# Four chained image layers: keeping the LSTM cell in PSUM and summing it by a matmul

## The chip, the cores and the metric

The kernel runs on all 8 NeuronCores of one Trainium2 chip. The batch of 16 images is split, two images per core, and no core talks to another. The metric is the device time of one execution in microseconds, that of the slowest core. TensorE (PE) does the matmuls, VectorE (DVE) and ScalarE (ACT) the elementwise work, GpSimd (POOL) a few adds, and SyncE (SP) issues most DMAs. "Row" below means an image row, which is the free dimension of nearly every operation of the last layer.

## The reference

x has the shape (16, 32, 256, 256). Each of four layers adds its result on the group-normalised x to x. The first is a 3x3 convolution with binarised weights, the second a spectral layer, the third a dynamic depthwise 3x3 convolution. The change touches only the fourth, a row LSTM over a skewed image:

```python
skewed = zeros((b, c, h, 2 * w - 1)).at[:, :, rows[:, None], cols].set(x)   # row r is shifted right by r
i2s = einsum('oc,bchy->bohy', W2, skewed) + b2[None, :, None, None]
xs = moveaxis(i2s[:, :, :, :w], 3, 0)                                       # one column per step, 256 steps
def step(carry, xt):
    pc, ph = carry
    ph_shift = pad(ph, ((0, 0), (0, 0), (1, 0)))[:, :, :-1]
    s2s = einsum('oc,bch->boh', W1_prev, ph_shift) + einsum('oc,bch->boh', W1_cur, ph) + b1[None, :, None]
    g = xt + s2s
    o, f, i = sigmoid(g[:, 0:32]), sigmoid(g[:, 32:64]), sigmoid(g[:, 64:96])
    gg = tanh(g[:, 96:128])
    nc = f * pc + i * gg
    nh = o * tanh(nc)
    return (nc, nh), nh
```

The layer's output is the stack of nh over the steps, and x is added to it. In step t the input of every row r > t is the same zero, so all those rows have the same state; only the first t + 1 rows and one more have to be computed.

## The kernel before, in words

`program` runs two convolution phases with a spectral phase between them and then `lstm_phase`, on which everything below bears. It reads the third layer's result from DRAM, with the normalisation folded into the input weights `wx`, and writes the output.

**Layout.** 64 partitions (`LOW`) hold 2 images x 32 channels of the upper 128 image rows, the other 64 (`HIGH`) those of the lower 128. `img` holds the whole image, loaded by SP in four parts by rows (`PARTS`), each with one DMA for either half. `hid` is a ring of 8 steps of hidden states, once unshifted in `LOW` and once shifted by a row in `HIGH`, so that one matmul over 128 partitions takes both terms. The gates come in two pairs of 64 partitions (`GATES`): k = 0 gives f and i, k = 1 gives o and g. The sigmoids are computed as tanh, with the factors 0.5 folded in.

**Steps and chains.** The live rows `rows(t)` grow by 8 every 8 steps. When a step has more than 48 rows (`ALONE`), which is from step 40 on, they are split at `border(t)` into two chains, c = 0 and c = 1, handled one after the other by every engine; the border moves every 32 steps (`EPOCH`). Chain 1 needs the row above its first, and so chain 0's last hidden state; when the border moves, chain 0 needs chain 1's.

**One chain in one step.** TensorE adds two hidden matmuls, one per k (L1154), to sums in PSUM, which a set of input matmuls (L1141) has begun ahead: these cover four steps at once (`BATCH`), in blocks of up to 32 rows, and those for the next four steps are issued in portions behind the hidden matmuls. ScalarE takes the tanh of both sums (L1176). VectorE forms three products on 64 partitions: fc (L1229), ig (L1232), and the new cell (L1235), where it waits for its own results through a semaphore. ScalarE takes the tanh of the cell (L1181), and VectorE writes the hidden state twice (L1245), with small extra operations in a step before growth (L1251, L1255). Between cell and hidden state VectorE does pieces of the output, 32 rows of four steps each (L1274, L1277), 8 pieces for every four steps, dead rows included.

**Order of work.** All of it is written out by hand: each engine's instructions are issued in program order, and semaphores tie them together. Each chain has semaphores of its own.

**Output.** For the first 12 batches of four steps (`EARLY`) VectorE only halves and GpSimd adds the image (L1307); later VectorE does both. SP stores a chunk of 32 steps (`chunk`, two buffers) as two DMAs of 1 MB (L1089).

## Time and profile before

| | before |
|---|---|
| runs | 1561.78, 1565.35, 1565.44 us |
| median | 1565.35 us |
| profiled execution | 1576.77 us |
| its span, slowest core (core 7) | 1575.0 us |
| spans of the 8 cores | 1558.5 to 1575.0 us |
| mean granted TensorE clock, cores 0 to 3 and 4 to 7 (median) | 0.729 and 0.706 |
| busy in the span: PE, DVE, ACT, POOL | 78%, 63%, 34%, 7% |

The span runs from the first to the last instruction of a core. "Busy" is the share of the span in which an engine had an instruction. A granted clock of 1 is 2.4 GHz and 0.5 is 1.2 GHz. In lists of instructions, a line gives the start, the duration, the engine, the line of the kernel, the operation and what it writes and reads; brackets give the idle time before it and what ended it. PEld is TensorE's weight load, and one fp32 matmul appears as two records.

### The profile page before, as it was taken

The page shows a single profiled execution, that of the slowest core. Times are in us where ns is not written, and L with a number is a line of the kernel's source. Part 1 is how long each engine was busy: PE and PEld are TensorE (multiplying, and loading weights), DVE is VectorE, ACT ScalarE, POOL GpSimd, SP SyncE. Part 2 cuts the span into 40 slices and gives each one's busy share as a digit, 9 for nine tenths or more (in the row PEclk, how much of TensorE's full clock was granted, in tenths as well). Part 3 has the DMA queues.
Part 4 walks back from the last instruction along what each step waited for, and adds up shares of the span by engine and source line. Part 5 has one row for each costly group of instructions (what it writes and reads, how often), then busy time and mean ns, then how long its engine had stood idle before and what let it go on. Part 6 is the DMA issues. An engine that isn't in the chain of part 4 may idle for free.

```text
span 1575.0 us, 18210 instructions; the slowest of 8 cores (1558.5 to 1575.0 us)
## 1 busy us (share of the span) xinstructions
PE 1228.0 (78%) x5832; PEld 872.2 (55%) x5832; DVE 997.6 (63%) x3600; ACT 543.2 (34%) x1712; POOL 115.8 (7%) x169
## 2 busy tenths in 40 slices
PE   0698999571979999924558999999999988876662
PEld 0232333151734443313447899889999987775552
DVE  4345221444736452223558899898898998998995
ACT  0121222314531412212224444444444444444442
POOL 0111110002421112100100000000000000000000
PEclk9987888675779999955555555555555566779995
DMA  9698695789944457669630030300300202202203
GB/s 196 159 258 237 174 324 148 198 201 154 190 110 122 121 134 195 169 128 198 115 51 3 1 54 1 54 1 1 54 1 15 41 1 27 28 1 26 29 1 54
DMA packets 250240, 156.45 MB, mean 99 GB/s; under 512 B 141888, under 2 KB 241792, under 8 KB 250112
## 3 DMA queue, kind: packets, MB, share of 16 engines
q1 hardware_dynamic: 230320, 119.62, 37.2%
q0 software_dynamic: 10368, 34.09, 8.0%
q10 hardware_dynamic: 9456, 1.57, 0.6%
q8 instruction: 47, 0.77, 0.2%
q14 instruction: 49, 0.40, 0.1%
HBM read 70.56 MB, written 50.59 MB: 77 GB/s over the span
## 4 chain that ended last, share of the span: by engine, by line
DVE 32%; PE 15%; ACT 3%; issue 3%; DMA 2%; SPq 0%; DVEq 0%
DVE hid_ls L1245 10%; PE sums_ls L1154 10%; DVE ig_ls L1232 5%; DVE cell_ls L1235 5%; DVE chunk_ls L1277 5%; PE sums_ls L1141 5%; DVE fc_ls L1229 4%; DMA img_ls<-x 2%; ACT tc_ls L1181 2%; DVE chunk_ls L1274 1%; ACT gate_ls L1176 1%; DVE hid_ls L1251 0%; DVE cell_ls L1255 0%; SPq L1099 0%; SPq L1095 0%
## 5 line engine op out<-in xcount | busy, mean ns | idle before, releaser
L1154 PE MATMUL sums_ls<-hid_ls,wh 128*128 128x128 f32 (+23 forms) x1888 | 466.0, 391 | 151.0 <-DVE hid_ls L1245 117.4
L1154 PEld LDWEIGHTS sums_ls<-hid_ls,wh 128*128 128x128 f32 x1888 | 402.3, 297 | 201.3 <-DVE hid_ls L1245 99.4
L352 PE MATMUL cps_l<-xb_l,wf_l 128*64 128x512 f32 x744 | 367.8, 654 | 0.0
L1141 PE MATMUL sums_ls<-img_ls,wx 128*128 128x128 f32 (+13 forms) x1360 | 348.4, 382 | 14.6 <-DMA img_ls<-x 14.6
L1176 ACT ACTIVATE gate_ls<-sums_ls,bias 128x128 f32<-128x128 f32 (+23 forms) x944 | 280.0, 313 | 119.6 <-PE sums_ls L1154 93.3
L1141 PEld LDWEIGHTS sums_ls<-img_ls,wx 128*128 128x128 f32 (+1 forms) x1360 | 295.4, 288 | 17.8 <-DMA img_ls<-x 8.2
L1181 ACT ACTIVATE tc_ls<-cell_ls 64x45 f32<-64x45 f32 (+11 forms) x472 | 124.9, 265 | 375.0 <-DVE cell_ls L1235 375.0
L1245 DVE SCALAR_TENSOR_TENSOR hid_ls<-gate_ls,tc_ls 64x128 f32<-64x128 f32 (+23 forms) x944 | 218.1, 231 | 22.9 <-ACT tc_ls L1181 1.1
L500 ACT ACTIVATE oc_l<-cps_l,nb_l 128x512 f32<-128x512 f32 x128 | 87.7, 687 | 340.1 <-PE cps_l L352 299.9
L350 PE MATMUL cps_l<-xa,wf_l 128*64 128x512 f32 x384 | 194.9, 661 | 3.3 <-issue 2.8
L672 DVE BATCH_NORM_STATS2 ost_l<-oc_l 128x6 f32<-128x512 f32 x128 | 81.8, 682 | 175.4 <-ACT oc_l L500 174.8
L350 PE MATMUL cps_l<-xa_l,wf_l 128*64 128x512 f32 x384 | 184.5, 646 | 0.0
L1277 DVE SCALAR_TENSOR_TENSOR chunk_ls<-hid_ls,img_ls 64x128 f32<-64x128 f32 (+7 forms) x466 | 154.6, 341 | 6.4
L1229 DVE SCALAR_TENSOR_TENSOR fc_ls<-gate_ls,cell_ls 64x45 f32<-64x45 f32 (+11 forms) x472 | 108.0, 229 | 78.4 <-ACT gate_ls L1176 65.7
L1232 DVE SCALAR_TENSOR_TENSOR ig_ls<-gate_ls 64x45 f32<-64x45 f32 (+11 forms) x472 | 109.8, 233 | 23.4 <-ACT gate_ls L1176 16.2
L350 PEld LDWEIGHTS cps_l<-xa_l,wf_l 128*64 128x64 f32 x384 | 55.7, 146 | 120.1 <-issue 119.9
L1235 DVE SCALAR_TENSOR_TENSOR cell_ls<-fc_ls,ig_ls 64x45 f32<-64x45 f32 (+11 forms) x472 | 108.2, 229 | 16.2
L350 PEld LDWEIGHTS cps_l<-xa,wf_l 128*64 128x64 f32 x384 | 54.2, 149 | 112.6 <-issue 110.9
L352 PEld LDWEIGHTS cps_l<-xb_l,wf_l 128*64 128x64 f32 x744 | 106.5, 148 | 0.0
L530 DVE BATCH_NORM_STATS2 ist_l<-xa_l 128x6 f32<-128x512 f32 x64 | 41.0, 682 | 37.3 <-DMA xa_l<-in_x_dram 37.3
L530 DVE BATCH_NORM_STATS2 ist_l<-xa 128x6 f32<-128x512 f32 x64 | 40.4, 683 | 32.5 <-DMA xa<-in_x_dram 22.5
L390 PE MATMUL yps_l<-ew,gs_l 128*128 128x256 f32 x192 | 52.5, 420 | 8.2 <-ACT gs_l L464 5.7
(155 smaller groups left out, 611.1 us busy)
## 6 DMA issues: line engine op xcount, KB each, us to landing
x<-oc_l SPq DMA_DIRECT2D x252, 128.0 KB, 4.2
xb_l<-xa POOLq DMA_DIRECT2D x64, 258.0 KB, 4.9
xb_l<-xa_l POOLq DMA_DIRECT2D x64, 258.0 KB, 4.8
out_dram<-chunk_ls SPq DMA_DIRECT2D x15, 1024.0 KB, 16.6
img_ls<-x SPq DMA_DIRECT2D x4, 2560.0 KB, 36.9
xa<-in_x_dram SPq DMA_DIRECT2D x32, 256.0 KB, 11.5
xa_l<-in_x_dram SPq DMA_DIRECT2D x32, 256.0 KB, 11.7
xa<-x SPq DMA_DIRECT2D x8, 1024.0 KB, 12.5
```

The source lines that it names most:

```text
L350: ins = nc.tensor.matmul(cps[0:2 * C, b], wf[u][:, dw], xa[u][:, k:k + GK, dw:dw + W], **f)
L352: ins = nc.tensor.matmul(cps[2 * C:P, b], wf[u][:, dw], copy_b[:, :, dw:dw + W], **f)
L500: nc.scalar.activation(oc[o][:, GK * g:GK * (g + 1)], cps[:, (2 * h + g) % 4], ACT.Identity, bias=nb[u][:, 0:1]).then_inc(evac, 1)
L1141: nc.tensor.matmul(sums[:, c, m % 2, k, a - r0:b - r0], tile(wx[half], k)[used], x, start=a == r0, stop=False, skip_group_check=True)
L1154: nc.tensor.matmul(sums[:, c, m % 2, k, 0:r1 - r0, tau], tile(wh, k), hid[:, (t - 1) % RING, r0:r1], start=False, stop=True, skip_group_ch ...
L1176: nc.scalar.activation(gate[k][:, r0:r1], sums[:, c, t // BATCH % 2, k, 0:r1 - r0, t % BATCH], ACT.Tanh, bias=bias[:, k:k + 1]).then_inc(g ...
L1181: nc.scalar.activation(tc[:, r0:r1], cell[:, r0:r1], ACT.Tanh, scale=0.5).then_inc(tanh_ready[c], 1)
L1229: v.scalar_tensor_tensor(out=fc[:, now], in0=gate[0][LOW, now], scalar=1.0, in1=cell[:, now], op0=ALU.add, op1=ALU.mult)
L1232: v.scalar_tensor_tensor(out=ig[:, now], in0=gate[0][HIGH, now], scalar=1.0, in1=gate[1][HIGH, now], op0=ALU.add, op1=ALU.mult).then_inc(p ...
L1235: v.scalar_tensor_tensor(out=cell[:, now], in0=fc[:, now], scalar=0.5, in1=ig[:, now], op0=ALU.mult, op1=ALU.add).then_inc(cell_ready[c], 1)
L1245: ins = v.scalar_tensor_tensor(out=h[of, r0 + shift:r1 + shift], in0=gate[1][LOW, now], scalar=1.0, in1=tc[:, now], op0=ALU.add, op1=ALU.mult)
L1277: ins = v.scalar_tensor_tensor(out=to, in0=of, scalar=0.5, in1=x, op0=ALU.mult, op1=ALU.add)
```

## The change

It is confined to `lstm_phase` and a new argument. What it does:

- Two chains begin at step 64 instead of 40 (`ALONE`).
- From step 64 on the cell lives in PSUM (`cg`, a bank per chain, cell in `LOW`, tanh of g in `HIGH`). ScalarE takes three gate activations per chain instead of two: f with i, then g into `cg`, then o. VectorE forms one product over 128 partitions, (tanh + 1) times `cg`, into `terms`. A matmul with the constant `mix` (the identity over 64 partitions stacked twice, the upper one halved) sums both halves into the new cell.
- To free two banks, the sums have three slots instead of four, and chain 1's batches of input sums are offset by two steps; `next_of`, `slot` and `bank_of` order them. Counted over all steps, hidden matmuls go from 944 to 896, input matmuls from 680 to 694, and 384 cell matmuls are added.
- Output: GpSimd's adds are gone. VectorE writes pieces of up to 64 rows over the rows that can be live in a chunk, one per step for up to four steps of a batch (up to 4 pieces instead of 8), and in steps with one chain behind the hidden state. Rows that are dead for a whole chunk are filled later by `late_output`, 80 pieces of 8 or 16 rows by 32 steps, from `edge`, in which ScalarE keeps the last row's state by two copies every fourth step.
- The image is loaded as six DMAs instead of eight, four for the upper half first.

```diff
-ALONE = 48
+ALONE = 2 * EPOCH + 1
-PARTS = (0, 16, 48, 88, HALF)
+PARTS = ((0, 0, 16), (0, 16, 32), (0, 32, 64), (0, 64, HALF), (1, 0, 64), (1, 64, HALF))
+PIECE = 64
...
+        def batch(c, t):
+            if c == 0:
+                return t // BATCH * BATCH, t // BATCH * BATCH + BATCH
+            start = max((t - 2) // BATCH * BATCH + 2, first_of[1])
+            return start, min((t - 2) // BATCH * BATCH + 2 + BATCH, STEPS)
...
+        def next_of(c, t):
+            if t < first_of[1]:
+                t1 = batch(0, t)[1]
+                return [(0, t1), (1, t1)] if t1 == first_of[1] else [(0, t1)]
+            of = (t - first_of[1]) // 2 % 2 == 0
+            t1 = batch(of, t)[1]
+            return [(int(of), t1)] if t1 < STEPS else []
+
+        def slot(c, t):
+            if t < first_of[1]:
+                return t % BATCH, BATCH
+            i = 2 * (t % 2) + c
+            return (i, 4) if (t - first_of[1]) // 2 % 2 == 0 else (i - 1, 3)
...
             for half in range(2):
+                sp.dma_start(mix[both[half]], ident[0:NB * C, 0:NB * C]).then_inc(mix_loaded, 16)
...
+            def hidden_sums(c, t, r0, r1):
+                pe.wait_ge(hid_ready[0], done(0, t))
+                if t > first_of[1] and (c == 1 or grows(t)):
+                    pe.wait_ge(hid_ready[1], done(1, t) - 1)
+                for k in range(2):
+                    nc.tensor.matmul(sum_of(c, t, k, r0, r1), tile(wh, k), hid[:, (t - 1) % RING, r0:r1],
+                                     start=False, stop=True, skip_group_check=True).then_inc(sums_ready[k][c], 1)
+
+            def cell_sum(c, t, r0, r1):
+                pe.wait_ge(parts_ready[c], done(c, t))
+                nc.tensor.matmul(cg[LOW, c, r0:r1], mix[:], terms[:, r0:r1], start=True, stop=True,
+                                 skip_group_check=True).then_inc(cell_ready[c], 1)
...
                 for c, r0, r1 in chains(t):
+                    hidden_sums(c, t, r0, r1)
+                    ahead_sums(c, t)
+                    if t >= first_of[1]:
+                        cell_sum(c, t, r0, r1)
...
+            def gates_apart(c, t, r0, r1):
+                now, i = slice(r0, r1), done(c, t)
+                act.wait_ge(sums_ready[0][c], i)
+                nc.scalar.activation(gate[0][:, now], sum_of(c, t, 0, r0, r1), ACT.Tanh,
+                                     bias=bias[:, 0:1]).then_inc(gates_ready[0][c], 1)
+                act.wait_ge(sums_ready[1][c], i)
+                nc.scalar.activation(cg[HIGH, c, now], sum_of(c, t, 1, r0, r1)[HIGH], ACT.Tanh,
+                                     bias=bias[HIGH, 1:2]).then_inc(gates_ready[1][c], 1)
+                nc.scalar.activation(gate[1][LOW, now], sum_of(c, t, 1, r0, r1)[LOW], ACT.Tanh,
+                                     bias=bias[LOW, 1:2]).then_inc(o_ready[c], 1)
...
                 cell_tanh(0, t, *now[0][1:])
+                if t % BATCH == 0 and 0 < t <= STEPS - CW:
+                    c, t0 = len(chains(t - 1)) - 1, t - BATCH
+                    act.wait_ge(hid_ready[c], done(c, t - 1) + (c == 0))
+                    for of, at in ((LOW, rows(t0) - 1), (HIGH, rows(t0))):
+                        ins = nc.scalar.copy(edge[of, t0:t], hid[of, t0 % RING:t0 % RING + BATCH, at])
+                    ins.then_inc(edge_kept, 1)
...
+            def new_terms(c, t, r0, r1):
+                now, i = slice(r0, r1), done(c, t)
+                dve.wait_ge(gates_ready[0][c], i)
+                dve.wait_ge(gates_ready[1][c], i)
+                v.scalar_tensor_tensor(out=terms[:, now], in0=gate[0][:, now], scalar=1.0, in1=cg[:, c, now],
+                                       op0=ALU.add, op1=ALU.mult).then_inc(parts_ready[c], 1)
...
+                    if len(now) == 1:
+                        new_cell(c, t, r0, r1)
+                    else:
+                        new_terms(c, t, r0, r1)
+                    if c == 0 and len(now) == 2 and m and tau < len(pieces(m - 1)):
+                        output(m - 1, tau)
+                    if c == 1 and late_at(t):
+                        late_output(*late_at(t))
                     new_hidden(c, t, r0, r1)
...
-            for m in range(EARLY):
-                t0 = BATCH * m
-                to = chunk[:, t0 // CW % 2, :, t0 % CW:t0 % CW + BATCH]
-
-                pl.wait_ge(halved, m + 1)
-                nc.gpsimd.tensor_tensor(to, to, cells[:, :, PAD + t0:PAD + t0 + BATCH], ALU.add).then_inc(added, 1)
```

## Rows read from the trace of the kernel before

**Rows 1.** The page's 40 slices of the span: TensorE's granted clock in tenths.

```profile
PEclk9987888675779999955555555555555566779995
```

**Rows 2.** Windows: stretch; length, PE, PEld, DVE, ACT, POOL busy; clock; DMA share, GB/s.

```profile
699.06:897.88 198.82, 127.48 (x474) 110.79 (x473) 122.74 (x599) 67.14 (x264) 14.90 (x12) 0.50 0.47 82
897.88:1145.53 247.65, 241.06 (x1024) 226.77 (x1025) 221.52 (x1002) 121.62 (x479) 0.00 (x0) 0.50 0.17 26
1145.53:1554.35 408.82, 326.07 (x1749) 303.27 (x1749) 369.59 (x1417) 181.81 (x673) 0.00 (x0) 0.72 0.14 16
1120.00:1160.00 40.00, 39.50 (x182) 38.73 (x181) 35.81 (x153) 19.61 (x72) 0.00 (x0) 0.50 0.10 15
1240.00:1280.00 40.00, 36.60 (x176) 34.94 (x176) 36.45 (x144) 18.29 (x69) 0.00 (x0) 0.59 0.00 1
1440.00:1480.00 40.00, 25.41 (x169) 21.70 (x168) 36.66 (x134) 17.07 (x65) 0.00 (x0) 0.96 0.51 53
```

**Rows 3.** Image load: SP's earlier issues, waits (total, times, longest), DMA issues (landing).

```profile
682.31 1.69 SPq L1095 DMA_DIRECT2D st_ls<-stats  x4
...
PE sums_ls L1141 <- DMA img_ls<-x: 14.6, 2, 8.1
...
img_ls<-x SPq DMA_DIRECT2D x2, 1024.0 KB, 10.6
```

**Rows 4.** Timeline of VectorE, beside one of GpSimd's adds.

```profile
773.07 1.09 DVE L1229 SCALAR_TENSOR_TENSOR fc_ls<-gate_ls,cell_ls 64x33 f32<-64x33 f32 x1 [1.05 <-ACT gate_ls L1176]
```

**Rows 5.** Timeline of one chain: steps of 9 and of 41 rows.

```profile
701.45 1.02 PE L1154 MATMUL sums_ls<-hid_ls,wh 128*128 128x9 f32 x4 [1.37 <-DVE hid_ls L1245]
...
703.85 1.02 PE L1154 MATMUL sums_ls<-hid_ls,wh 128*128 128x9 f32 x4 [0.80 <-DVE hid_ls L1245]
...
818.06 0.40 DVE L1245 SCALAR_TENSOR_TENSOR hid_ls<-gate_ls,tc_ls 64x41 f32<-64x41 f32 x2
...
818.51 1.08 PE L1154 MATMUL sums_ls<-hid_ls,wh 128*128 128x41 f32 x4 [1.15 <-DVE hid_ls L1245]
...
819.53 0.20 DVE L1229 SCALAR_TENSOR_TENSOR fc_ls<-gate_ls,cell_ls 64x41 f32<-64x41 f32 x1 [1.07 <-ACT gate_ls L1176]
819.96 0.20 DVE L1232 SCALAR_TENSOR_TENSOR ig_ls<-gate_ls 64x41 f32<-64x41 f32 x1 [0.23 <-ACT gate_ls L1176]
...
820.42 0.49 DVE L1274 TENSOR_SCALAR chunk_ls<-hid_ls 64x128 f32<-64x128 f32 x2
820.42 0.24 ACT L1181 ACTIVATE tc_ls<-cell_ls 64x41 f32<-64x41 f32 x1 [0.49 <-DVE cell_ls L1235]
```

**Rows 6.** Timeline where step 64 begins.

```profile
897.12 0.15 DVE L1251 SCALAR_TENSOR_TENSOR hid_ls<-gate_ls,tc_ls 64x8 f32<-64x8 f32 x1
...
897.88 1.05 PE L1154 MATMUL sums_ls<-hid_ls,wh 128*128 128x45 f32 x4 [1.63 <-DVE cell_ls L1255]
...
899.30 0.20 DVE L1232 SCALAR_TENSOR_TENSOR ig_ls<-gate_ls 64x45 f32<-64x45 f32 x1 [0.23 <-ACT gate_ls L1176]
```

**Rows 7.** Groups by form: VectorE from 1100 us; weight loads from 440 to 690 us.

```profile
L1277 DVE SCALAR_TENSOR_TENSOR chunk_ls<-hid_ls,img_ls 64x128 f32<-64x128 f32 x229 | 83.2, 365 | 3.1
...
L1277 DVE SCALAR_TENSOR_TENSOR chunk_ls<-hid_ls,img_ls 64x68 f32<-64x68 f32 x8 | 2.1, 269 | 0.3
...
L352 PEld LDWEIGHTS cps_l<-xb_l,wf_l 128*64 128x64 f32 x372 | 48.8, 138 | 0.0
```

**Rows 8.** Timeline of core 0 at the higher clock, 109 rows.

```profile
1298.01 0.52 PEld L1154 LDWEIGHTS sums_ls<-hid_ls,wh 128*128 128x128 f32 x4 [2.99 <-issue]
1298.04 0.67 PE L1154 MATMUL sums_ls<-hid_ls,wh 128*128 128x109 f32 x4 [2.83 <-DVE cell_ls L1255]
...
1298.52 0.60 ACT L1176 ACTIVATE gate_ls<-sums_ls,bias 128x109 f32<-128x109 f32 x2 [1.59 <-PE sums_ls L1154]
...
1298.90 0.27 DVE L1229 SCALAR_TENSOR_TENSOR fc_ls<-gate_ls,cell_ls 64x109 f32<-64x109 f32 x1 [1.01 <-ACT gate_ls L1176]
```

**Rows 9.** Timeline of ScalarE before the first gate.

```profile
687.88 1.28 ACT L1176 ACT_TABLE_LOAD   x1
```

189 lines of the change are left out of this document (118 added, 71 removed).

## The prediction

> **What bounds the kernel now.** The page's forty slices come first: in the second half TensorE's granted clock is at its lower level (1.2 GHz) in 15 slices on end and rises only in the last ones [rows 1]. That half is the LSTM, the only part that the change touches. Its stretches, cut at the first hidden matmuls of steps 0, 64 and 144, show three regimes [rows 2]. Steps 0 to 63 take 198.82 us with no engine over two thirds busy: a latency chain. Steps 64 to 143 take 247.65 us, 3.10 a step, with VectorE busy for 221.52 and TensorE for 241.06 of them, clock 0.50: both are full. Steps 144 to the last take 408.82 us, about 3.65 a step; TensorE is still saturated at 1120 to 1160 us (39.50 of 40), the clock rises from about 1240 us, and at 1440 to 1480 us TensorE is busy 25.41 of 40 while VectorE is at 36.66. So VectorE is the common bound, with TensorE level with it while its clock is low. Behind the last tanh at 1554.35 us only the last output and its stores are left, some 20 us, which keep their size (four pieces of 256 elements for eight of 128).
>
> The profiled execution took 1576.77 us (span 1575.0), 11.4 over the median of 1565.35. I work out a difference in its trace and put it on the median.
>
> **Steps 0 to 63: cheaper.** Three things go.
> 1. Start. The first step waits for the first image part, two DMAs of 1024 KB, 10.6 us from issue to landing [rows 3]. After the change one of them is enough: half of that, 5.3 us, less two more small DMAs on SP's queue ahead of it at 1.69/4 = 0.42 us each [rows 3]. The first hidden matmul moves from 699.06 to about 694.8.
> 2. TensorE then waited once more, 8.1 us, for the second part [rows 3], a pair of 2048 KB. Now it is 1024 KB, landing another 5.3 us after the first, about 699, and it is wanted in step 4, at about 704. Gone. The next parts double while a step takes 2.4 us or more, so nothing is late in its place; the upper half, 8 MB, is only wanted from step 40 on (VectorE's late pieces) and from step 60 on (TensorE). The whole image had landed before GpSimd's first add, beside which the product at 773.07 stands [rows 4]; step 40 is then at about 797, later than that.
> 3. GpSimd's twelve adds go, 14.90 us in all [rows 2]. A VectorE product of 33 rows beside one took 1.09 us [rows 4], where one of 41 rows takes 0.20 alone [rows 5], so each add costs about 1 us.
>
> I price what is left from clean steps instead of subtracting. From one first hidden matmul to the next it is 703.85 - 701.45 = 2.40 us at 9 rows. At 41 rows [rows 5]: matmul at 818.51, second product can start at 819.96 (1.45 later), tanh at 820.42 for 0.24, products for the hidden state 0.40, and 0.05 to the matmul (818.46 to 818.51): 1.91 + 0.24 + 0.03 + 0.40 + 0.05 = 2.63. There the output piece stood between tanh and hidden state until 820.91 and cost about 0.25; the change issues it behind, in the 1.07 us in which VectorE waits for the gates. That slope, 0.0072 a row, gives 2.80 at 65 rows; the mean of 9 to 65 rows is 2.60. 64 x 2.60 = 166.5, and 3.2 for the eight growth steps, each with three small operations like the one of 0.15 [rows 6]. A late piece of 512 elements, by 1.6 ns per element ((365 - 269)/60) and 0.16 us beside them [rows 7], takes up to 0.98 us and just fits into 1.07; if it didn't, 8 x 0.3 us. Step 64 begins at 694.8 + 169.7 = 864.5 in place of 897.88: **-33.4 us**. This includes that steps 40 to 63 are one chain now.
>
> **Steps 64 to 143: dearer.** VectorE's work falls: three products per chain become one, and two pieces of 0.365 us per step become one of about 0.16 + 256 x 1.6 ns = 0.57 [rows 7]. That is off the path if something else sets the step, and I think it does. In the code TensorE issues, for each chain, the two hidden matmuls, some input matmuls and then the cell's matmul, which waits for VectorE's product, which waits for the cell gate and both input gates. The other chain's hidden matmuls stand behind that wait on TensorE. Before, TensorE never waited inside a chain, so the chains overlapped; now each half-step is a ring TensorE, ScalarE, ScalarE, VectorE, TensorE. Its length at the low clock:
> - first hidden matmul (897.88) to the start of the product that needs both gates (899.30): 1.42 at 45 rows [rows 6]
> - the one product: as one product of 45 rows, 0.20 [rows 6]. It reads PSUM and runs on 128 partitions instead of 64; no row has that pair, I take no difference and keep 0.1 for the range
> - to TensorE 0.05 as above
> - TensorE until the next hidden weights can be loaded: two passes of a 128x64 weight load of 0.138 [rows 7], at most 0.28, at least one of them, 0.14. I take 0.25, nearer to the full pair, because the weights are loaded only once the wait is over (below).
>
> Together 1.92, 3.84 a step. The single chain's 0.0072 us per row is for six operations in a row, of which the ring holds three; with half of it the half-step is 1.98 at about 60 rows and 2.04 at 75. The input matmuls fit in between: two of them end 8 records x 0.22 (39.50/182 [rows 2]) = 1.76 after the start, before the cell's matmul. Two ScalarE copies every fourth step and the growth add 0.05 to 0.1. So 32 x 3.88 + 32 x 4.05 + 16 x 4.18 = 320.7, and 1.5 for each of two changes of the border, where chain 0 has to wait for chain 1: 323.7 for 247.65, **+76.0 us**. Hidden by nothing: TensorE waits, and everything waits for it.
>
> A word on weight loads: in every row here where a hidden matmul waited for VectorE, its load began with it, not earlier (1298.01 and 1298.04) [rows 8]. The Trainium skill, "TensorE: Matmul & The Clock Gate", Part 3 "The mechanism", says that the queue pulls weight loads ahead of matmuls in flight. If it did so past the wait, the 0.25 would go; that is a rival below.
>
> **The clock, and steps 144 to 255.** At the higher level the same ring is shorter. On core 0, 109 rows: matmul 1298.04, gates start 1298.52 and run 0.60 [rows 8], so both are there after 1.08; then 0.03, the product 0.27 (109 rows [rows 8]), 0.05, and 0.15 for the loads (half the low clock's, rounded up): 1.58. By the same slope 1.53 at 93 and 1.63 at 128. When does the clock rise? Before, in this core near step 170 [rows 2], with TensorE at its fullest. Now TensorE has one matmul more per chain (384, against 14 more input matmuls, 680 to 694, and 48 fewer hidden ones), but also waits. I place it around step 152, bounds step 96 and step 171, and take it to hold better than before (0.59 at first [rows 2]), since a high clock now shortens the step and so packs TensorE's work more densely, while before VectorE kept the pace. Steps 144 to 159 half and half: 16 x 3.65 = 58.4. Then nine tenths at the high level: steps of 3.16, 3.24 and 3.31 (twice the half-step, plus 0.1 for growth and copies, 0.05 at the end), one tenth at 4.4: 3.28, 3.36 and 3.42, x 32 = 321.9. Three border changes 4.5. Sum 384.8 for 408.82: **-24.0 us**.
>
> The step then has VectorE at 2 x 0.27 + 4 x 0.27 + 0.57 = 2.2 of 3.24, ScalarE at eight operations of 0.3 = 2.4: neither is the bound.
>
> **Sum.** -33.4 + 76.0 - 24.0 = +18.6: 1595.4 for the profiled execution, 1584 on the median.
>
> **Rivals.**
> A. The high clock comes early, from step 96. For it: one more matmul per chain. Against: TensorE was busy 39.50 of 40 at 0.50 before [rows 2]. 48 steps at 3.1 in place of 4.09: -48, 1536. Faster than before. This is the one on the other side, and it decides once the clock is up before about step 125. 15%.
> B. The clock rises as late as before and flickers as before. 27 steps of 144 to 170 at 4.35 for about 3.45: +24; then three tenths low for one: 85 x 0.2 x 1.1 = +19: 1627. 15%.
> C. TensorE's weights are loaded during the wait. Some 98 low-clock steps x 2 x 0.25 and 94 high x 2 x 0.15: -77, 1507. Against it the row above. 3%.
> D. Nothing waits for TensorE, VectorE's relief counts in full: of six products and two pieces, 6 x 0.24 + 2 x 0.365 = 2.2 a step, 1.4 go: over 1 us a step, 192 steps, under 1370. It needs the ring not to be one; 1%.
> E. The copies on ScalarE force table loads, 57 pairs at 1.28 us, which add 73 us and make 1657 with one a pair [rows 9]; only a change of function in the set would force it. 2%.
> As to the wording, no matmul goes as spare: the counts above rise. That changes nothing in the sum.
>
> **How the numbers follow.** My forecast has 64%. Its own range is 1584 +- 25: the two unknown prices (0.1 for the product, 0.1 for the loads) are 0.1 x 2 x 80 = 16 us each at the low clock, the clock's start is some 9 us for eight steps. The range for eight in ten runs towards A and B: 1540 to 1630. What a measurement of this kernel can tell from no change is 0.3%, 4.7 us. Slower: 51 of the 64, B, E: 68%. Same: 9%. Faster: A, C, D and the lower end of the forecast, 4: 23%.
>
> **What will show it.** Right: steps near 3.9 us from step 64, TensorE waiting for VectorE's product at its cell line, VectorE under seven tenths, the clock at 0.50 until about step 150 and then mostly high with steps near 3.2; step 64 some 33 us earlier. Wrong: steps under 3.5 us at clock 0.50 (the ring is shorter), a clock above 0.50 before step 125, a first step later than 696, or ScalarE at nine tenths.

## The result, and the profile after

The changed kernel takes 1763.82 us (median of 4 runs, 1763.07 to 1770.94) against 1564.69 for the kernel before (4 runs): ratio 1.128, 95% interval 1.126 to 1.130. It is 199 us slower where I had forecast 19 slower, far outside my range of 1540 to 1630. The direction was right, the size was not. In some executions the cores of one die run at a lower granted clock and take longer; medians and ratios here leave out the two in which that happened, one of e7_split and one of e9_scalar_copies.

All stage times below run from tanh to tanh (the start of ScalarE's tanh of the cell, first chain, at steps 0, 64 and 144, and the last one), as medians over the eight cores. That leaves out how long the phase ahead took on a core: core 7 of before, from which most rows above are, and core 6 entered the LSTM 9 to 17 us later than the other six.

```
kernel           steps 0-63   64-143   144-255   TensorE idle in 64-143
before              198.8      248.2     405.9     6.6 of 247.7 [rows 2]
after               169.8      358.3     524.6    30.6 of 358.3
difference          -28.9     +110.1    +118.7
```

The three sum to +199.9; what is left is the start of the phase: from SP's first issue in it to the first tanh 15.9 to 18.0 us in cores 0, 3 and 7, and 18.5 to 21.0 before.

From the page of the kernel after: the clock in 40 slices, and groups of instructions (busy, mean ns | idle before, and what ended it).

```profile
PEclk9998997768999995555555555555555555657996
...
L1358 DVE SCALAR_TENSOR_TENSOR hid_ls<-gate_ls,tc_ls 64x109 f32<-64x109 f32 (+26 forms) x896 | 207.2, 231 | 305.2 <-ACT tc_ls L1273 299.0
...
L1231 PE MATMUL cg_ls<-terms_ls,mix_ls 128*64 128x45 f32 (+20 forms) x768 | 193.4, 351 | 79.3 <-DVE terms_ls L1346 74.7
...
L1273 ACT ACTIVATE tc_ls<-cg_ls 64x128 f32<-64x128 f32 (+20 forms) x384 | 90.2, 235 | 252.9 <-PE cg_ls L1231 252.9
L1346 DVE SCALAR_TENSOR_TENSOR terms_ls<-gate_ls,cg_ls 128x128 f32<-128x128 f32 (+20 forms) x384 | 92.9, 242 | 230.9 <-ACT cg_ls L1265 230.7
```

The clock line answers [rows 1]: the low level now lasts nearly to the end. The groups show the ring: TensorE waits for the terms, the terms for ScalarE's g gate, the tanh for the cell matmul. But TensorE's wait is only 79 us over 384 matmuls, 0.2 each, beside 193 us of the matmul's own busy time. A wait so short still lets the ring set the step, but it says that TensorE's queue is hardly shorter than the ring, which I had not worked out.

Windows of core 0: steps 64 to 143, then to about step 198, then a stretch at the higher clock. The columns are those of [rows 2].

```profile
850.01:1208.33 358.32, 327.77 (x1353) 278.39 (x1353) 142.29 (x617) 180.88 (x681) 0.00 (x0) 0.50 0.08 13
1208.33:1480.00 271.67, 257.86 (x1056) 218.49 (x1056) 110.49 (x415) 135.44 (x464) 0.00 (x0) 0.50 0.10 16
1660.00:1748.00 88.00, 67.01 (x386) 51.12 (x386) 45.79 (x151) 53.25 (x161) 0.00 (x0) 0.89 0.00 1
```

VectorE is at 0.40, 0.41 and 0.52, ScalarE at 0.50 to 0.61. TensorE is busy 0.91 and 0.95 in the first two.

A half-step at the low clock, core 0, 45 rows (start, duration, engine, line, operation, idle before it). It answers [rows 6].

```profile
906.73 1.08 PE L1225 MATMUL sums_ls<-hid_ls,wh 128*128 128x45 f32 x4
...
907.42 0.30 ACT L1262 ACTIVATE gate_ls<-sums_ls,bias 128x45 f32<-128x45 f32 x1 [0.39 <-PE sums_ls L1225]
907.85 0.27 ACT L1265 ACTIVATE cg_ls<-sums_ls,bias 64x45 f32<-64x45 f32 x1
...
908.22 0.20 DVE L1346 SCALAR_TENSOR_TENSOR terms_ls<-gate_ls,cg_ls 128x45 f32<-128x45 f32 x1 [0.69 <-ACT cg_ls L1265]
908.47 0.29 PEld L1231 LDWEIGHTS cg_ls<-terms_ls,mix_ls 128*64 128x64 f32 x2 [0.82 <-DVE terms_ls L1346]
...
908.85 0.29 PEld L1225 LDWEIGHTS sums_ls<-hid_ls,wh 128*128 128x128 f32 x1
...
908.96 0.20 ACT L1273 ACTIVATE tc_ls<-cg_ls 64x45 f32<-64x45 f32 x1 [0.52 <-PE cg_ls L1231]
```

Read as the prediction was built: 1.49 to the product (1.42 forecast), 0.20 (0.20), 0.05 (0.05), and 0.38 from the cell matmul to the next hidden one (0.25): 2.12 in place of 1.92. This half-step has no input matmuls; most have. One with two input matmuls (four records), core 0 as well:

```profile
879.17 0.93 PEld L1225 LDWEIGHTS sums_ls<-hid_ls,wh 128*128 128x128 f32 x4
...
879.98 0.97 PEld L1208 LDWEIGHTS sums_ls<-img_ls,wx 128*128 128x128 f32 x4
...
880.62 0.19 DVE L1346 SCALAR_TENSOR_TENSOR terms_ls<-gate_ls,cg_ls 128x28 f32<-128x28 f32 x1 [0.62 <-ACT cg_ls L1265]
...
881.05 0.29 PEld L1231 LDWEIGHTS cg_ls<-terms_ls,mix_ls 128*64 128x64 f32 x2
...
881.40 0.93 PEld L1225 LDWEIGHTS sums_ls<-hid_ls,wh 128*128 128x128 f32 x4
```

Here the product ends at 880.81 and the cell matmul's load begins only at 881.05, behind the input matmuls: this half-step, 2.23 long, waits for TensorE's own queue.

The same at the higher clock, 121 to 128 rows, which answers [rows 8].

```profile
1700.67 0.71 PE L1225 MATMUL sums_ls<-hid_ls,wh 128*128 128x128 f32 x4
...
1701.20 0.37 ACT L1262 ACTIVATE gate_ls<-sums_ls,bias 128x128 f32<-128x128 f32 x1 [0.15 <-PE sums_ls L1225]
...
1701.59 0.33 ACT L1265 ACTIVATE cg_ls<-sums_ls,bias 64x128 f32<-64x128 f32 x1
1701.95 0.36 ACT L1267 ACTIVATE gate_ls<-sums_ls,bias 64x128 f32<-64x128 f32 x1
1702.03 0.29 DVE L1346 SCALAR_TENSOR_TENSOR terms_ls<-gate_ls,cg_ls 128x128 f32<-128x128 f32 x1 [0.31 <-ACT cg_ls L1265]
...
1702.36 0.19 PEld L1231 LDWEIGHTS cg_ls<-terms_ls,mix_ls 128*64 128x64 f32 x2 [0.71 <-DVE terms_ls L1346]
...
1702.73 0.30 PEld L1225 LDWEIGHTS sums_ls<-hid_ls,wh 128*128 128x128 f32 x2 [0.17 <-issue]
```

0.53 + 0.83 + 0.29 + 0.04 + 0.37 = 2.06 where 1.58 at 109 rows (0.48 + 0.63 + 0.27 + 0.05 + 0.15), 1.63 at 128, was forecast. The gates follow each other at 0.39 and 0.36, not 0.25 to 0.3, and the cell matmul holds TensorE for 0.37, not 0.15.

### The profile page after: what moved, and what is told of

Its sections match the earlier page's. It is cut to its first block, busy times and chain, and to the rows that moved or that the text cites. A ratio compares the mean times of both kernels' runs of the same rounds, so it can differ in the third digit from the quotient of the medians.

```text
span 1769.1 us, 19606 instructions; the slowest of 8 cores (1743.5 to 1769.1 us)
## 1 busy us (share of the span) xinstructions
PE 1417.7 (80%) x6532; PEld 990.2 (56%) x6532; DVE 741.2 (42%) x2434; ACT 695.8 (39%) x2136; POOL 101.3 (6%) x157
## 4 chain that ended last, share of the span: by engine, by line
PE 45%; ACT 7%; DVE 6%; issue 3%; DVEq 0%; DMA 0%; SPq 0%
PE sums_ls L1225 25%; PE cg_ls L1231 10%; PE sums_ls L1208 10%; ACT cg_ls L1265 3%; DVE terms_ls L1346 3%; DVE hid_ls L1358 2%; ACT gate_ls L1262 1%; ACT gate_ls L1256 1%; ACT tc_ls L1273 1%; DVE ig_ls L1336 1%; DVE cell_ls L1339 1%; DMA st_ls<-stats 0%; DVEq L1345 0%; DVE wx L1321 0%; DVE hid_ls L1364 0%
## 5 line engine op out<-in xcount | busy, mean ns | idle before, releaser
L1225 PE MATMUL sums_ls<-hid_ls,wh 128*128 128x128 f32 (+28 forms) x1792 | 476.4, 413 | 70.6 <-DVE hid_ls L1358 54.5
L1208 PE MATMUL sums_ls<-img_ls,wx 128*128 128x128 f32 (+12 forms) x1388 | 358.8, 396 | 0.4 <-DVE bias L1326 0.4
L1358 DVE SCALAR_TENSOR_TENSOR hid_ls<-gate_ls,tc_ls 64x109 f32<-64x109 f32 (+26 forms) x896 | 207.2, 231 | 305.2 <-ACT tc_ls L1273 299.0
L1231 PE MATMUL cg_ls<-terms_ls,mix_ls 128*64 128x45 f32 (+20 forms) x768 | 193.4, 351 | 79.3 <-DVE terms_ls L1346 74.7
L1273 ACT ACTIVATE tc_ls<-cg_ls 64x128 f32<-64x128 f32 (+20 forms) x384 | 90.2, 235 | 252.9 <-PE cg_ls L1231 252.9
L1346 DVE SCALAR_TENSOR_TENSOR terms_ls<-gate_ls,cg_ls 128x128 f32<-128x128 f32 (+20 forms) x384 | 92.9, 242 | 230.9 <-ACT cg_ls L1265 230.7
L1231 PEld LDWEIGHTS cg_ls<-terms_ls,mix_ls 128*64 128x64 f32 x768 | 104.5, 194 | 151.6 <-DVE terms_ls L1346 138.8
L1262 ACT ACTIVATE gate_ls<-sums_ls,bias 128x128 f32<-128x128 f32 (+20 forms) x384 | 127.2, 331 | 137.3 <-PE sums_ls L1225 128.1
L1267 ACT ACTIVATE gate_ls<-sums_ls,bias 64x128 f32<-64x128 f32 (+20 forms) x384 | 125.3, 326 | 9.7
L1265 ACT ACTIVATE cg_ls<-sums_ls,bias 64x128 f32<-64x128 f32 (+20 forms) x384 | 113.6, 296 | 34.0
## 6 DMA issues: line engine op xcount, KB each, us to landing
out_dram<-chunk_ls SPq DMA_DIRECT2D x15, 1024.0 KB, 15.9
```

The source lines that it names most:

```text
L1208: nc.tensor.matmul(sums[:, bank_of(c, t), k, a - r0:b - r0], tile(wx[half], k)[used], x, start=a == r0, stop=False, skip_group_check=True)
L1225: nc.tensor.matmul(sum_of(c, t, k, r0, r1), tile(wh, k), hid[:, (t - 1) % RING, r0:r1], start=False, stop=True, skip_group_check=True).the ...
L1231: nc.tensor.matmul(cg[LOW, c, r0:r1], mix[:], terms[:, r0:r1], start=True, stop=True, skip_group_check=True).then_inc(cell_ready[c], 1)
L1262: nc.scalar.activation(gate[0][:, now], sum_of(c, t, 0, r0, r1), ACT.Tanh, bias=bias[:, 0:1]).then_inc(gates_ready[0][c], 1)
L1265: nc.scalar.activation(cg[HIGH, c, now], sum_of(c, t, 1, r0, r1)[HIGH], ACT.Tanh, bias=bias[HIGH, 1:2]).then_inc(gates_ready[1][c], 1)
L1267: nc.scalar.activation(gate[1][LOW, now], sum_of(c, t, 1, r0, r1)[LOW], ACT.Tanh, bias=bias[LOW, 1:2]).then_inc(o_ready[c], 1)
```

## The experiments

Two theories at first. **R**: the wait for VectorE in TensorE's queue makes each half-step a ring. **L** (later called W): the cell matmul's own time in TensorE's queue sets the step. "Steps 64-143" and "144-255" are the stages of the table above.

```
run                steps 64-143  144-255   median    ratio to before (95%)
e1_vector_cell        252.2       415.9    1542.6    0.988 (0.986-0.990)
e2_cell_apart         314.0       381.2    1581.0    1.012 (1.006-1.018)
e3_cell_bf16          324.7       481.0    1687.0    1.080 (1.078-1.082)
e4_order              381.3       565.1    1829.9    1.171 (1.169-1.173)
e5_twice              393.4       546.2    1817.6    1.163 (1.160-1.167)
e6_work               315.5       463.3    1658.0    1.061 (1.058-1.064)
e7_split              258.6       424.6    1556.5    0.997 (0.994-0.999)
e8_small_pieces       250.6       409.2    1535.2    0.982 (0.980-0.985)
e9_scalar_copies      250.7       371.3    1501.4    0.962 (0.959-0.966)
e10_copies_early      283.6       375.8    1539.3    0.986 (0.984-0.989)
e11_wide              356.8       469.6    1706.1    1.090 (1.087-1.093)
e12_copies_176        250.7       372.9    1501.8    0.960 (0.957-0.962)
e13_work_wide         293.1       431.3    1600.0    1.025 (1.021-1.029)
```

Steps 0 to 63 took 169.3 to 170.0 us in every one of them.

### One part undone: VectorE keeps the cell

```
# TensorE, ScalarE, VectorE from step 64 on
-                    if t >= first_of[1]:
-                        cell_sum(c, t, r0, r1)
-                    gates_apart(c, t, ...)
+                    gates(c, t, ...)
-                        new_terms(c, t, r0, r1)
+                    new_cell(c, t, r0, r1)
```

> The changed kernel with one part undone: from step 64 on the cell is again kept by VectorE with three products per chain, and TensorE has no cell matmul; the start of the second chain at step 64, the image parts, the larger output pieces and the staggered input matmuls stay. Theory R (the wait for VectorE's product in TensorE's queue makes each half-step a ring) and theory L (the cell matmul's own time on TensorE, 1.4 us a step by its busy time, is what lengthens the steps) both expect the whole loss and more to go: steps 0 to 63 keep their 169.8 us (33 less than before), steps 64 to 143 come near the 3.10 us of before, 1564.7 - 33 = 1532, and to 1500 if one output piece of 0.57 in place of two of 0.365 counts. Rival O (the larger pieces, the staggered input matmuls or the copies on ScalarE cost a good part of the 199 us): it stays above 1600.

1542.6 us: the whole loss and some 20 us more are gone, so the cell matmul and what belongs to it cost 221 us, and the rest of the change taken together gains. Rival O falls for the most part. But the later stages are 4 and 10 us longer than before (252.2 and 415.9 against 248.2 and 405.9), so the larger pieces brought no relief; the run with small pieces below takes that up. Window of core 2, steps 64 to 143:

```profile
851.51:1103.69 252.18, 239.97 (x1031) 226.92 (x1031) 206.37 (x936) 128.90 (x520) 0.00 (x0) 0.50 0.14 18
```

### The cell matmul without its wait

```
             def cell_sum(c, t, r0, r1):
-                pe.wait_ge(parts_ready[c], done(c, t))
-                nc.tensor.matmul(cg[LOW, c, r0:r1], mix[:], terms[:, r0:r1], ...).then_inc(cell_ready[c], 1)
+                owed.append(c)
+                while next_of(c, t) and slot(c, t)[0] >= 0 and owed:
+                    owed.pop()
+                    n = (r1 - r0 + BATCH - 1) // BATCH
+                    nc.tensor.matmul(sums[LOW, bank_of(*next_of(c, t)[0]), 0, 0:n], mix[:], zeros[:, 0:n * BATCH], ...)
...
-                act.wait_ge(cell_ready[c], done(c, t))
+                act.wait_ge(cell_ready[c] if t < first_of[1] else parts_ready[c], done(c, t))
```

> The changed kernel with the cell matmul still issued in the same number and size, but on constant zeros and into another PSUM bank, without waiting for VectorE; the tanh of the cell waits for VectorE's product instead and reads a cell that is not updated (the cell's update is left out). TensorE keeps its work and leaves the ring. Theory R: TensorE no longer waits inside a chain, the chains overlap again, steps at the low clock fall from 4.2-4.9 to the 3.1-3.5 of before, about 1560 to 1600 in all. Theory L: only the idle time ahead of the cell matmul goes (79 us over the whole run), steps at the low clock stay near 3.9 to 4.4, about 1685 in all, unless the clock rises sooner.

The spare matmul works on zeros, and the cell's update is left out. In 20 of the 21 half-steps without input matmuls (of 160) it is put off and goes out with the next half-step's, two in a row.

1581.0 in all, as R said, but not in the way R said. Windows of core 3: steps 64 to 143, and a stretch at the higher clock.

```profile
849.11:1163.12 314.01, 312.81 (x1350) 275.02 (x1349) 139.62 (x618) 178.57 (x680) 0.00 (x0) 0.50 0.10 14
1420.00:1540.00 120.00, 111.99 (x778) 91.00 (x776) 87.69 (x301) 101.70 (x319) 0.00 (x0) 1.00 0.12 19
```

With no wait inside a chain, TensorE is busy 312.8 of 314.0 us: at the low clock it is simply full, at 3.93 a step, which is what L said. Of the 110 us that this stage lost, 66 come without the wait and 44 more with it; these are differences between runs and not yet shares of the two causes. In steps 232 to 247 with the granted clock at 1.00, a step takes 3.03 to 3.07 us here and 4.04 to 4.13 in the changed kernel: there it is R that counts. The clock is up between steps 168 and 176 here (in four of the cores it dips once more at step 192), in the changed kernel at about 200.

### The cell matmul in one pass (bf16)

```
-        terms = sb("terms", [P, H])
+        terms = ctx.enter_context(nc.sbuf_tensor("terms_ls", [P, H], BF16))
+        mix16 = ctx.enter_context(nc.sbuf_tensor("mix16_ls", [P, NB * C], BF16))
...
-                nc.tensor.matmul(cg[LOW, c, r0:r1], mix[:], terms[:, r0:r1], ...)
+                nc.tensor.matmul(cg[LOW, c, r0:r1], mix16[:], terms[:, r0:r1], ...)
```

> The changed kernel with the cell matmul in bf16 (terms and mix rounded to bf16): one pass in place of two, the wait for VectorE's product stays. Theory R with the link from the cell matmul to the next hidden matmul as the mis-sized term (0.38 to 0.62 us at the low clock where 0.25 was predicted): the link shrinks by some 0.3 us, 0.6 a step, 192 steps, about 1650 in all. Theory L: TensorE's work falls by about 1.0 us a step, about 1575 to 1600. If neither the passes nor TensorE's work matter (the gates' chain alone), it stays above 1730.

1687.0, between the two: neither size was right. From the load of the cell matmul to that of the next hidden one the trace has 0.20 us on average in steps 64 to 143, where the fp32 one has 0.06 + 0.35 = 0.41. The 0.21 times 160 is 33.6, and the stage lost 358.3 - 324.7 = 33.6. So in this stage the link counts in full. It was mis-sized in the prediction by 0.41 - 0.25 = 0.16, which is 26 of the 34.6 us by which the stage exceeds the 323.7 forecast.

### TensorE's order alone: the cell matmul behind the other chain's hidden matmuls

```
+            behind = []
             for t in range(STEPS):
                 for c, r0, r1 in chains(t):
+                    if behind and c == 0 and grows(t):
+                        cell_sum(*behind.pop())
                     hidden_sums(c, t, r0, r1)
+                    if behind:
+                        cell_sum(*behind.pop())
                     ahead_sums(c, t)
                     if t >= first_of[1]:
-                        cell_sum(c, t, r0, r1)
+                        behind.append((c, t, r0, r1))
```

> The changed kernel with TensorE's order alone changed: the cell matmul of a chain is issued behind the other chain's next hidden matmuls (except where the border grows), so nothing but a cell matmul stands behind its wait. Same work on every engine. Theory R: the chains overlap again, steps fall to 3.2 to 3.6, about 1560 to 1620. Theory L: TensorE's work is the same, only its waits go (79 us ahead of the cell matmul), about 1685. If the cell matmul is now late for its own chain (it stands behind hidden matmuls that wait), up to 1800.

Slower still, 1829.9: the last sentence was the right one, and its "up to 1800" too low. A half-step of core 1 at the low clock:

```profile
1001.77 0.29 PEld L1231 LDWEIGHTS cg_ls<-terms_ls,mix_ls 128*64 128x64 f32 x2
...
1002.25 0.20 ACT L1279 ACTIVATE tc_ls<-cg_ls 64x44 f32<-64x44 f32 x1 [0.90 <-PE cg_ls L1231]
...
1002.56 0.41 DVE L1364 SCALAR_TENSOR_TENSOR hid_ls<-gate_ls,tc_ls 64x44 f32<-64x44 f32 x2 [0.89 <-ACT tc_ls L1279]
...
1003.06 0.22 DVE L1352 SCALAR_TENSOR_TENSOR terms_ls<-gate_ls,cg_ls 128x61 f32<-128x61 f32 x1
1003.09 0.93 PEld L1225 LDWEIGHTS sums_ls<-hid_ls,wh 128*128 128x128 f32 x4 [0.44 <-issue]
...
1004.10 0.29 PEld L1231 LDWEIGHTS cg_ls<-terms_ls,mix_ls 128*64 128x64 f32 x2
```

The terms for the second cell matmul are finished at 1003.28, but hidden matmuls that started at 1003.09 stand ahead of it until 1004.10. They had waited for the hidden state, that for the tanh, that for the cell matmul at 1001.77. A new ring of 2.33, cell matmul, tanh, hidden state, hidden matmuls, cell matmul, took the place of one of 2.1 to 2.3. An engine that executes in order can't take a wait out of a chain by being asked for the other chain first, when that one waits on the same kind of step.

### The cell matmul twice

```
                 pe.wait_ge(parts_ready[c], done(c, t))
+                nc.tensor.matmul(cg[LOW, c, r0:r1], mix[:], terms[:, r0:r1], start=True, stop=True, ...)
                 nc.tensor.matmul(cg[LOW, c, r0:r1], mix[:], terms[:, r0:r1], start=True, stop=True,
```

> The changed kernel with the cell matmul issued twice per chain on the same data (the second overwrites the first and releases the tanh): it prices the cell matmul inside the ring. In the run with the cell matmul apart, TensorE was full at the low clock (312.8 of 314.0 us) with four more of its passes a step, 0.23 us each by the difference of busy passes and time. Theory W (TensorE's own work counts in full, in the ring as well): four more passes a step at 0.23 are +0.9 a step at the low clock, steps 64 to 143 go from 358 to about 430 us, and some +130 over the run unless the clock rises sooner: near 1890. By the 0.25 that the prediction took for two passes: +0.5 a step, 1860 or less. If the waits for the gates hide TensorE's work: under +20.

Steps 64 to 143 took 393.4, 35 more and not 72: theory W's price was wrong for a second matmul. Its two loads begin 0.107 us behind each other, 0.21 for the matmul, times 160 = 34. So a matmul of this kind costs 0.2 behind its like, and much more between hidden and input matmuls. What is dear is the change from one to the other. Beyond step 144 it cost only 22 more, with its clock up in steps 184 to 191 in seven of the eight cores, earlier than in the changed kernel.

### TensorE's work alone, beside VectorE's cell

```
# VectorE keeps the cell as in the first experiment; TensorE besides:
                     ahead_sums(c, t)
+                    if t >= first_of[1]:
+                        cell_sum(c, t, r0, r1)    # on zeros, waits for nothing, as in the second
```

> The kernel with VectorE's cell (the first experiment) plus one spare matmul of the cell matmul's size per chain, on zeros, that waits for nothing and that nothing waits for. Theory W: TensorE's own work is most of the loss at the low clock: steps 64 to 143 go from 252 us to about 314, the same as with the cell matmul apart (314.0), and TensorE is busy over 0.99 of it. Theory R (only the wait in the ring costs): steps 64 to 143 stay within 10 us of 252, since TensorE was busy 240 of 252 and waits for nothing. Afterwards the clock should rise by about step 170 as in the run with the matmul apart, and steps be 3.8 or less there, VectorE being the bound: 1590 to 1610 in all by W, under 1555 by R.

315.5 us for steps 64 to 143, against 252.2 without the spare matmul: theory W's number (314), with no ring anywhere. In all it came to 1658, not 1590 to 1610: the clock did not hold its high level before step 200, and most steps stayed at 4.1 to 4.8 until there. Window of core 4, and then TensorE's weight loads there (the group of two starts 0.21 apart):

```profile
848.59:1164.12 315.53, 313.90 (x1350) 275.49 (x1350) 207.01 (x936) 139.41 (x520) 0.00 (x0) 0.50 0.09 14
...
1001.46 0.55 PEld L1209 LDWEIGHTS sums_ls<-img_ls,wx 128*128 128x128 f32 x2
1002.15 0.29 PEld L1237 LDWEIGHTS sums_ls<-zeros_ls,mix_ls 128*64 128x64 f32 x2
1002.54 0.50 PEld L1226 LDWEIGHTS sums_ls<-hid_ls,wh 128*128 128x128 f32 x2
```

Nothing waits here. Loads of 128 columns begin 0.21 us apart. The first of 64 columns comes 0.48 behind the last of 128 (1001.67), and the next of 128 another 0.39 on. Over steps 64 to 143 the means are 0.50 ahead, 0.07 within and 0.35 behind. Taken out, the hidden load would follow at 0.21: the matmul adds 0.70 us to the queue. Two passes of 128 columns would add 0.43. The spare matmuls add 139 x 0.70 + 20 x 0.21 = 102 us in all and the stage grew by 63, so 39 us fell into gaps, though TensorE had been busy 240 of 252: its busy share makes the queue look fuller than it is. At the pitch of 0.213, the 1031 records of the first experiment are 220 us.

### ScalarE's second gate in two instructions

```
-                    nc.scalar.activation(gate[k][:, r0:r1], sum_of(...), ACT.Tanh, ...)     # k = 1, 128 partitions
+                    nc.scalar.activation(gate[1][HIGH, r0:r1], sum_of(...)[HIGH], ACT.Tanh, ...)
+                    nc.scalar.activation(gate[1][LOW, r0:r1], sum_of(...)[LOW], ACT.Tanh, ...)
```

> The kernel with VectorE's cell (the first experiment) with the second gate pair's tanh in two ScalarE instructions of 64 partitions, both into SBUF, as the changed kernel has them into PSUM and SBUF. At high clock the changed kernel's gates followed each other at 0.39 and 0.36 us (start to start, 121 to 128 rows), where the two whole ones of the kernel before followed at 0.25. If the split is what spaces them, the pitch here is 0.35 or more and a half-step that hangs on ScalarE grows by 0.1; if it is the PSUM target of the middle one, the pitch stays at 0.25. In all within 15 us of 1543, since VectorE sets the steps there.

Timeline of ScalarE, core 3, higher clock:

```profile
1504.40 0.35 ACT L1255 ACTIVATE gate_ls<-sums_ls,bias 128x128 f32<-128x128 f32 x1
1504.77 0.36 ACT L1258 ACTIVATE gate_ls<-sums_ls,bias 64x128 f32<-64x128 f32 x1
1505.16 0.36 ACT L1260 ACTIVATE gate_ls<-sums_ls,bias 64x128 f32<-64x128 f32 x1
```

0.37 and 0.39 with all targets in SBUF: the split spaces them, not the PSUM target. Two whole gates overlapped, 0.60 for the pair [rows 8], also at 128 rows: they start 0.25 apart in the first experiment. Why the halves do not overlap is not shown. A change of shape alone is not it: the two halves have the same shape and start 0.39 apart, and in the first experiment (core 2) a tanh of 64 partitions and a gate of 128 start 0.21 apart:

```profile
1501.56 0.31 ACT L1270 ACTIVATE tc_ls<-cell_ls 64x128 f32<-64x128 f32 x1 [1.07 <-DVE cell_ls L1333]
1501.77 0.74 ACT L1254 ACTIVATE gate_ls<-sums_ls,bias 128x128 f32<-128x128 f32 x2
```

In all the split cost 14 us, at the end of what was expected.

### Small output pieces

```
-PIECE = 64
+PIECE = 32
# VectorE: one piece in the gap of each chain, late pieces in the gaps left free
-                    if c == 0 and len(now) == 2 and m and tau < len(pieces(m - 1)):
-                        output(m - 1, tau)
-                    if c == 1 and late_at(t):
-                        late_output(*late_at(t))
+                    if (t, c) in fill:
+                        do, what = fill[t, c]
+                        do(*what)
```

> The kernel with VectorE's cell (the first experiment) with output pieces of 32 rows (128 elements) again, one in each chain's gap between the new cell and the hidden state, and the late pieces in the gaps that these leave free. The first experiment took 252.2 and 415.8 us for steps 64 to 143 and 144 to 255, the kernel before 248.4 and 405.9, though VectorE does less work there. Theory P (a 0.57 us piece in one chain's gap outlasts the wait for the tanh of 0.5 us, where 0.365 fits): both stages come to 248 and 406 or less, 1528 or less in all. Rival: the staggered input matmuls or ScalarE's copies cost these 14 us; then it stays within 4 us of 1543, or is slower by the added instructions.

1535.2: 7.4 us of the 14 came (250.6 and 409.2), so theory P is right for half, and the other half was not looked into. The larger pieces, which I had counted as relief for VectorE, cost time. That a piece which outlasts its gap delays the chain fits this, but the edit also moved the late pieces, and the two were not run apart.

### ScalarE makes the upper copy of the hidden state

```
# from step COPIES on: 160, 72 and 176 in the three runs
-                for of, shift in ((LOW, 0), (HIGH, 1)):
+                for of, shift in ((LOW, 0), (HIGH, 1))[:1 if t >= COPIES else 2]:
...
+            # ScalarE, behind the other chain's gates (ahead of them where the border grows)
+                nc.scalar.copy(hid[HIGH, t % RING, r0 + 1:end + 1], hid[LOW, t % RING, r0:end]).then_inc(hid_ready[c], 1)
```

> The kernel of the small pieces, and from step 160 on ScalarE copies the hidden state to the upper 64 partitions, where VectorE made it by a second product (two of ten VectorE products of 0.28 us a step go, ScalarE gets two copies of about 0.3). There VectorE was busy 73.4 of 80 us and ScalarE 34.3. Theory V (after step 160 VectorE's queue sets the step, and with less of it TensorE is denser and its clock higher): steps of 3.6 to 3.85 us fall to 3.2 to 3.4, about 40 us less, near 1495. Rival: the copy lies on the chain behind the hidden product and behind the other chain's gates on ScalarE, the step then hangs on TensorE, gates, copy, TensorE: 1.65 a half-step at the low clock and no gain or a small loss, 1530 to 1545.

> The same with the copies on ScalarE from step 72 on. Between steps 72 and 160 TensorE is nearly full at the low clock (240 of 252 us), so relief of VectorE brings little there: theory V says 0 to 10 us less than with the copies from step 160. If the ring over ScalarE's copy counts (0.75 hidden matmuls, 0.55 gates, 0.25 copy: 1.6 a half-step against 1.45 to 1.65), steps 72 to 120 get 0.2 longer, some 10 us more.

> The small pieces with the copies on ScalarE from step 176 on, in place of 160. From step 160 to 175, at the low clock, the copies made steps of 3.76 to 3.81 us where 3.48 to 3.50 stood before; from step 176 on at the high clock 3.1 to 3.3 where 3.6 to 3.85 stood. If the clock rises at step 176 as it did there: 16 x 0.3 = 5 us less, near 1500. If the denser queue of steps 160 to 175 is what raised it, the high clock comes later: 1505 to 1515.

1501.4, 1539.3 and 1501.8. The windows of the small pieces alone (core 3) and of the copies from step 176 (core 3), both beyond about step 228:

```profile
1420.00:1500.00 80.00, 57.55 (x338) 51.77 (x338) 73.36 (x267) 34.33 (x125) 0.00 (x0) 0.83 0.05 8
```

```profile
1380.00:1440.00 60.00, 45.59 (x305) 38.92 (x306) 54.73 (x203) 43.25 (x153) 0.00 (x0) 0.97 0.21 31
```

Steps there go from 3.8 to 3.1 us, the clock from 0.83 to 0.97. So what the change was for, work taken off VectorE in the last hundred steps, does pay when it goes to an engine that has room and when nothing of the chain comes to stand behind another chain's wait on TensorE. At the low clock it does not: from step 72 on, the copies made steps 64 to 143 33 us longer, three times what I had feared. The 160 and the 176 can't be told apart (0.959 to 0.966 and 0.957 to 0.962). Both beat the kernel before by about 4%, the first experiment by 2.5 to 2.8%, and the small pieces, from which they differ by the copies alone, by 2.0 to 2.3%.

### The cell matmul's weights widened to 128 columns

```
-        mix = sb("mix", [P, NB * C])
+        mix = sb("mix", [P, P])                  # the upper 64 columns are zeros
...
-                nc.tensor.matmul(cg[LOW, c, r0:r1], mix[:], terms[:, r0:r1], ...)
+                nc.tensor.matmul(cg[:, c, r0:r1], mix[:], terms[:, r0:r1], ...)
```

> The changed kernel with the cell matmul's weights widened from 64 columns to 128 (the upper 64 are zeros and their output is overwritten by the next g gate). With TensorE full at the low clock, the start of the weight load of a cell matmul came 0.50 us behind that of the input matmul ahead (two loads of 128 columns: 0.21), its second load 0.07 later, and the next hidden matmul's load 0.35 after that: 0.70 more in the queue, where a matmul of 128 columns adds 2 x 0.213 = 0.43. Theory G (the change between weights of 64 and of 128 columns is what TensorE does not overlap): with 128 columns the three gaps are 0.21 each, the matmul costs 0.43, and at the low clock steps 64 to 143 fall from 358 us by 160 x 0.15 to 0.27 = 24 to 43, with 1700 to 1730 in all. Theory S (it is the change of what is multiplied, or the two passes of a full matmul's length, whatever the width): the gaps stay at 0.5 and 0.35, wider weights take as long or longer, 1764 or more.

1706.1: 58 us off the changed kernel for more multiplications, and in the range expected, but not by the way expected. At the low clock the gap behind fell from 0.35 to 0.23, the one within rose from 0.06 to 0.17: 0.40 for 0.41, and the stage gained only 1.6 us. So at the low clock the link of the ring is 0.40 with either width, and only the 0.50 ahead, which counts where the queue is behind the ring, went. At the higher clock the link to the next hidden load is 0.22 in place of 0.37 (core 2):

```profile
1640.22 0.30 PEld L1231 LDWEIGHTS cg_ls<-terms_ls,mix_ls 128*128 128x128 f32 x2 [0.71 <-DVE terms_ls L1347]
1640.44 0.53 PEld L1225 LDWEIGHTS sums_ls<-hid_ls,wh 128*128 128x128 f32 x4
```

Steps 232 to 247 at a granted clock of 1.00 fell from 4.04 to 4.13 down to 3.80 to 3.84, and the clock began to rise at about step 168, not 200.

### The same width with no wait

```
# the sixth experiment with the wide mix of the one above
-                    nc.tensor.matmul(sums[LOW, ...], mix[:], zeros[:, 0:n * BATCH], ...)
+                    nc.tensor.matmul(sums[:, ...], mix[:], zeros[:, 0:n * BATCH], ...)
```

> The kernel with VectorE's cell and the spare matmul on zeros that nothing waits for, with that matmul's weights widened from 64 columns to 128 (zeros in the upper 64). With 64 columns steps 64 to 143 took 315.5 us against 252.2 without the matmul, and its loads began 0.50, 0.07 and 0.35 us behind the one ahead: 0.70 a matmul where two loads of 128 columns add 0.43. Theory G (the change of the weights' width is what is not overlapped, with a free queue as in the ring): the gaps become 0.21 each, steps 64 to 143 come to 315.5 - 160 x 0.27 = 272, or to 252 + the part of 0.43 that fills idle time, 275 to 300; in all 1600 to 1640. Theory S (the zeros or the other operand's place cost it): the gap of 0.50 ahead of it stays, 310 or more, in all 1650 or more.

Theory G holds. The gap ahead is 0.21 on average (0.50 with 64 columns), 0.21 within and 0.23 behind. Steps 64 to 143 take 293.1, and 1600.0 in all. Weight loads of core 3:

```profile
1001.24 0.55 PEld L1209 LDWEIGHTS sums_ls<-img_ls,wx 128*128 128x128 f32 x2
1001.67 0.55 PEld L1237 LDWEIGHTS sums_ls<-zeros_ls,mix_ls 128*128 128x128 f32 x2
1002.09 0.97 PEld L1226 LDWEIGHTS sums_ls<-hid_ls,wh 128*128 128x128 f32 x4
```

From the first input load to the hidden load 0.85, where the 64 columns took 1.08. A matmul with half the weights costs more time than one with all, if its neighbours have 128. The Trainium skill, "TensorEngine Tiling (Array Packing)", section "Tiling Modes", has a rule that would have warned of this: "Changing tiling mode (not just tile) drains the TensorE". By that rule, if 64 columns among 128 count as such a change, the trace agrees: 0.29 more ahead of the load at 64 columns, nothing at 128.

## Why the prediction was wrong

**What held.** Steps 0 to 63 and the start: -33.4 forecast, -28.9 and about -3 measured (64 steps in 169.8 us, forecast 169.7), with the second wait on the image and the GpSimd adds gone. (The start is 0.2 us off in the prediction: 5.3 less 2 x 0.42 brings 699.06 to 694.6, not 694.8; nothing hangs on it.) VectorE stood under seven tenths, and TensorE waited for VectorE's product at the cell line, as listed. The single product and the 0.05 to TensorE had the forecast sizes. The forecast that VectorE would not be the bound held as well: it was busy 0.40 of steps 64 to 143.

**The step that failed first**, in steps 64 to 143, is the last term of the ring: "TensorE until the next hidden weights can be loaded ... I take 0.25". It measured 0.41 on average (0.38 in the half-step shown), and 0.37 at the higher clock where I had 0.15. I had bounded it by the duration of two weight loads, 0.28 [rows 7], but what counts is when the next load can begin; at 128 columns it was 0.40 as well, and one pass in bf16 gave 0.20. The other terms held. Here are the half-steps of this stage by the input matmuls in them, from one first hidden load to the next, as means over the eight cores (of e6_work only those with one spare matmul; the last half-step is left out):

```
input matmuls   half-steps   e1_vector_cell   after   e6_work (no wait)
none                21            1.48         2.19       -
one                 81            1.48         2.15      1.92
two                 57            1.76         2.39      2.36
```

The ring as forecast, 1.92 to 2.04, with 0.16 more is 2.08 to 2.20. That is what the half-steps with none or one take, and in them the cell matmul's load begins 0.05 behind the product, as drawn. So the ring is what sets 102 of the 159, and the link is 26 of the 34.6 us missed in this stage, as e3_cell_bf16 shows from the other side.

**The second step**, for the other 57, is this sentence: "The input matmuls fit in between: two of them end 8 records x 0.22 ... = 1.76 after the start, before the cell's matmul". The price per record was right for weights of 128 columns and was used for the gap to the cell matmul too, which is 0.50, not 0.22: with two input matmuls its load can start only at 7 x 0.213 + 0.50 = 1.99. It started at 1.93 on average, 0.17 behind the product and not 0.05, which is another 7 us. I had called TensorE full [rows 2] and then added a matmul per chain at 0.25 inside a ring and at nothing to TensorE's own sum. That sum alone makes the stage 315.5 (e6_work), just under my 323.7. From step 144 the queue counts more: in steps 144 to 167 at the low clock 42 of 48 half-steps have two input matmuls, and they last 2.43 us where I had 2.1 to 2.2.

Work and wait can't be added up as shares. Without the wait the stage takes 314.0 or 315.5, with it 358.3; but the wider weights, which took 22 us from the work alone (315.5 to 293.1), took 1.6 from the changed kernel. The 43 to 44 us between are these: where input matmuls stand ahead (139 of 160), the cell load comes 0.64 behind the last of them, 0.50 with no wait; where none do (21), it comes 1.19 behind the last hidden load, 0.42 in the one such place with no wait. That is 139 x 0.14 + 21 x 0.77 = 36. The other 8 are no wait: in 20 half-steps the spare matmul was put behind its like at 0.21, where between hidden matmuls it would have added 0.42 + 0.07 + 0.35 - 0.21 = 0.63.

**The clock.** "I place it around step 152" failed: in the slowest core it rose at about step 200 and stayed mixed (0.54 to 0.68) until step 224. On core 0 steps 144 to 199 took 281 us where the forecast has about 16 x 3.65 + 40 x 3.3 = 190. Of these 91 us, 54 are the late clock (56 steps at 4.35, the low-clock step of rival B, are 244) and 37 the longer low-clock step, 5.0. What decides when the clock rises stays open. The added matmul and the wait do not sort the runs: e2_cell_apart, with the matmul and no wait, was high from step 168 to 176 on; e6_work, also without a wait, held it only from step 200 to 208 on; and e5_twice, with the wait and two such matmuls, was at 0.95 to 1.00 in seven cores in steps 184 to 191 and fell back to 0.50 to 0.58 in five of them in the next eight. No row showed that one matmul more brings the rise from step 170 to 152. Rival B ("rises as late as before") had the right sign and 15%, and still a ring too short.

**The high-clock steps.** The forecast was 1.63 a half-step at 128 rows, the trace 2.06. Against the 1.58 at 109 rows, 0.22 is the cell matmul's link, 0.20 the gates (0.83 from the first to the product, for 0.60 + 0.03) and 0.05 the way from the hidden matmul to the first gate. e7_split shows where the second comes from: a gate pair cut into halves follows at 0.37 and 0.39. I had taken the pair of whole gates as the price of two gates and had not asked what splitting the second does. In steps 200 to 255, most of them at the higher clock, that makes 247 us (median core) where the forecast has 384.8 - 190 = 195. Then 144 to 255 came to +119 where I had -24.

**The rivals.** A and C did not happen: the clock stayed low at step 96, and the hidden weights were not loaded during the wait (0.35 behind the cell load in the fp32 runs with 64 columns, 0.20 in bf16). D asked for a chain without the ring; e2_cell_apart is that, and even so it took 1581, with TensorE full in steps 64 to 143. E had no part: the changed kernel loads a table once in this phase, as the kernel before does, and e1_vector_cell has the same copies on ScalarE and is faster than the kernel before.

**What stays open.** What makes the clock rise earlier or later. Why e1_vector_cell is 4 and 10 us slower than the kernel before in the later stages is explained for half (the pieces). What in detail the 0.23 behind a 128-column cell matmul at the low clock owes, and whether bf16 with 128 columns would bring the change's own ring below 3.8, was not tried.

## What to carry to other kernels

Before moving work to an engine, add it to that engine's own sum in every stage and not only to the chain: here the added matmul alone brought the stage from 252 to 315.5 us. Then size each link of the ring from where the next instruction can start: 0.16 us too little in one link, at two chains a step, was most of the miss at the low clock before step 144. A matmul whose weights have another width than its neighbours' is priced by the gaps between the starts of the loads around it (here 0.70 us against 0.43), not by its duration; zeros that fill it to the common width can be the cheaper choice where the queue is full (315.5 to 293.1), and change little where a ring sets the time (358.3 to 356.8). And work taken from the bound engine pays if it goes where there is idle time and no in-order queue of the critical chain is made to wait for it: two copies a step on ScalarE gave 2.0 to 2.3%, the cell on TensorE cost 14% against the first experiment.

## What the runs showed of the hardware that was not expected

- Weight loads of 128 columns in fp32 behind their like begin 0.213 us apart at the low clock, whether 16 or 128 columns are multiplied, and 0.11 at the higher one. A load of 64 columns behind one of 128 begins 0.50 later with no wait (about 0.3 at the higher clock), a load of 128 behind one of 64 at 0.35 (about 0.3); two of 64 in a matmul 0.06 apart, and a second matmul of 64 behind the first at 0.107 a load.
- Two ScalarE activations of 128 partitions and 109 rows run in 0.60 together [rows 8], and at 128 rows they start 0.25 apart, each 0.35 long; with the second split into two of 64 partitions, start to start is 0.36 to 0.39, though the halves have the same number of columns. A split half is as long as the whole (0.36 and 0.35).
- A VectorE product over 128 partitions with one operand in PSUM took 0.20 us at 45 rows and 0.29 at 128, the same as one over 64 partitions from SBUF, within 0.01.
- The g gate into PSUM ended 0.10 us before VectorE could start (907.85 + 0.27 to 908.22); I had used 0.03. The PSUM target is not the reason: in e7_split, with every ScalarE target in SBUF, VectorE's hidden state also starts 0.10 behind the tanh, in e1_vector_cell 0.03. In both places with 0.10 the code has VectorE wait for two semaphores in a row; whether that is the cause was not run by itself.
